# Half of the keys turned by VectorE in 32x32 blocks and moved by DMA; float32 products on column halves

## The chip, the cores and the metric

The kernel runs on one core of a Trainium2 chip. The metric is the device time of one execution in microseconds (us); lower is better.

## The reference

Two graph layers on x [4096, 512] with one adjacency matrix [4096, 4096] (int32). What matters here is layer 0, masked attention with 8 heads of 64 dimensions over all 4096 keys:

```python
q = x1.reshape(n, HEAD_SIZE, -1).transpose(1, 0, 2) * SCALE
k = x2.reshape(n, HEAD_SIZE, -1).transpose(1, 0, 2)
vv = v.reshape(n, HEAD_SIZE, -1).transpose(1, 0, 2)
scores = jnp.einsum('hnd,hmd->hnm', q, k)
scores = jnp.where(adj > 0, scores, NEG_FILL)
attn = jax.nn.softmax(scores, axis=-1)
out = jnp.einsum('hnm,hmd->hnd', attn, vv)
```

Its x1 is relu(layernorm(x)), and x + out goes on. Layer 1 takes, for each row, the mean over its first 64 neighbours, and two linear maps of 512x512 with leaky relus; the change does not touch it.

## The kernel before

`attention_inputs` normalizes x, turns the queries and writes them to a scratch tensor. `attention` is layer 0. `aggregate` is layer 1.

In `attention` a *step* is 256 query rows (two row blocks of 128) of one head: 128 steps, 16 a head; two steps are a pass of the loops (`p`), and `a` is the step's parity. A step has 16 *slots* (`i`), and every engine's program is the same list of slots. What a slot holds is set by lags, written out by hand: in each slot each engine does one piece of the newest step and pieces of older ones.

- Slot `i` on TensorE: two products of 512 keys of one row block (L405, queries in two halves, fp32r), then the transposes of the 256-key unit that is `T_LAG` = 19 slots old (L416, four of 128x128 for both row blocks), then the products with V of the unit `V_LAG` = 22 slots old (L434), two for each 128 keys: with the high and with the low part of the turned probabilities.
- VectorE: it adds the mask to the 512 scores and takes their maximum (L722), and makes the low part `pt_lo` by a subtraction (L499, `L_LAG` = 20). In head 0 it also turns the adjacency into masks (L150).
- ScalarE: it copies the turned probabilities out of PSUM as `pt_hi` (L522) and takes the exponentials, 1024 columns at a time (L531).
- A step's output in `po` holds the products with the high and low part of V in 128 rows; it is copied (L537), folded by a product with `fold` (L444) and scaled (L545).
- SP's queue issues the mask loads (L557), query loads (L562) and stores (L567), in one order. In head 0 it stores the masks that VectorE makes (L157). GpSimd splits queries, keys and values into high and low parts for the next head (L117 to L129, L630) and issues their DMAs.

Score products go to two PSUM buffers of 512 columns. TensorE waits with `ge(pe, s_msk, n - SBK + 1)` (L403) until the mask of the second last slot is done.

Of the kernel before, what the change touches and what calls it, by code (L numbers as in the profile page):

```python
# [31 lines left out]
EV = 8  # L32
T_LAG = CPS + 3
L_LAG = T_LAG + 1
V_LAG = T_LAG + 3
# [10 lines left out]
CPL, UPL = CPB // KL, UPS // KL  # L46
KW, VW = N // KC, NB // KC
assert UPS == CPS and UPS % EV == 0 and KC == CPB == SPH // 2
# [8 lines left out]
def passed(eng, sem):  # L57


    eng.sem_inc(sem, 1)  # L60


def build(nc, x, adj, x2t, v, wnb_t, bnb, wline_t, bline, out):
# [6 lines left out]
    v_scr = nc.dram_tensor("v_scr", (H - 1, P, NB, P), FR).ap()  # L70
    with ExitStack() as kernel_ctx:
# [3 lines left out]
        with ExitStack() as ctx:  # L75
# [3 lines left out]
            with ExitStack() as phase:  # L79
                layer_1 = [(wnb_t.rearrange("(k p) c -> p k c", p=P), weights[:, 0]),  # L80
                           (wline_t.rearrange("(k p) c -> p k c", p=P), weights[:, 1]),
                           (bnb, biases[:, 0, :]), (bline, biases[:, 1, :])]
                attention(nc, phase, common, adj, x2t, v, q_scr, mask_scr, k_scr, v_scr, att_scr, layer_1)
# [8 lines left out]
def shared_tensors(nc, ctx, weights):  # L92
# [10 lines left out]
    c.v_st = sb("v_st", [P, NB, P], FR)  # L103
# [8 lines left out]
    c.s_khi, c.s_ksplit, c.s_vhi, c.s_vsplit = (sem(f"s_{n}") for n in ("khi", "ksplit", "vhi", "vsplit"))  # L112
# [10 lines left out]


def split_values(pool, c, dst, raw, n):

    pool.tensor_copy(dst[:, :, 0:DH], raw).then_inc(c.s_vhi, 1)
    pool.wait_ge(c.s_vhi, n + 1)
    pool.tensor_tensor(dst[:, :, DH:], raw, dst[:, :, 0:DH].bitcast(F32), ALU.subtract).then_inc(c.s_vsplit, 1)  # L129
# [31 lines left out]
def attention_inputs(nc, ctx, c, x, adj, x2t, v, q_scr, mask_scr):  # L161
# [20 lines left out]
    v_raw = sb("v_raw0", [P, NB, DH], F32)  # L182
# [8 lines left out]
    s_v0 = [sem(f"s_v0{g}") for g in range(LK)]  # L191
# [11 lines left out]
    with nc.Block() as block:  # L203
# [39 lines left out]
        def _(act):  # L243
# [4 lines left out]
            values = v.rearrange("(t p) c -> p t c", p=P)  # L248
            for g in range(LK):
                blocks = slice(g * NB // LK, (g + 1) * NB // LK)  # L250
                act.dma_start(v_raw[:, blocks], values[:, blocks, 0:DH]).then_inc(s_v0[g], 16)
# [22 lines left out]
        def _(pool):  # L274
# [20 lines left out]
            pool.wait_ge(c.s_ksplit, KC)  # L295
            for q in range(KC):
                if q % (KC // LK) == 0:
                    pool.wait_ge(s_v0[q * LK // KC], 16)
                blocks = slice(q * VW, (q + 1) * VW)
                split_values(pool, c, c.v_st[:, blocks], v_raw[:, blocks], q)  # L300
# [21 lines left out]
def attention(nc, ctx, c, adj, x2t, v, q_scr, mask_scr, k_scr, v_scr, att_scr, layer_1):  # L322
# [9 lines left out]
    def sem(name):  # L332
# [3 lines left out]
    pr = [[sb(f"pr{a}{b}", [P, N], F32) for b in range(RB)] for a in range(2)]  # L336
    mask = c.mask
    k_raw = sb("k_raw", [P, KW], F32)
    v_raw = sb("v_raw", [P, VW, DH], F32)
    k_part = sb("k_part", [P, KW], FR)  # L340
    v_part = sb("v_part", [P, VW, P], FR)
    q_raw = sb("q_raw", [P, 2, ROWS], F32)
    q_st = sb("q_st", [P, 2, 2, ROWS], FR)
    pt_hi = sb("pt_hi", [P, EV, 2, ROWS], FR)
    pt_lo = sb("pt_lo", [P, EV, 2, ROWS], FR)
    o_sb = sb("o_sb", [P, 2, ROWS], F32)
    att_sb = sb("att_sb", [P, 2, RB, DH], F32)
    cmax = sb("cmax", [P, 2, RB, CPB], F32)
# [10 lines left out]
    s_qk, s_pv, s_msk, s_max, s_exp, s_t, s_hi, s_lo, s_o, s_fold, s_den, s_rden, s_att = (  # L359
        sem(f"s_{n}") for n in ("qk", "pv", "msk", "max", "exp", "t", "hi", "lo", "o", "fold", "den", "rden", "att"))  # L360
# [3 lines left out]
    s_kraw, s_vraw, s_kout, s_vout = (sem(f"s_{n}") for n in ("kraw", "vraw", "kout", "vout"))  # L364
# [8 lines left out]
    def part(p, i, lag):  # L373


        n = SLOTS * p + i - lag
        there = not isinstance(p, int) or 0 <= n < STEPS * UPS
        g = (i - lag) % SLOTS
        return n, g // UPS, g % UPS, g, there

    def slots(eng, slot):

        for i in range(SLOTS):
            slot(0, i)
        with eng.Fori(1, PAIRS) as p:
            for i in range(SLOTS):
                slot(p, i)
        for i in range(V_LAG + 4):
            slot(PAIRS, i)

    with nc.Block() as block:
        @block.tensor
        def _(pe):
            def slot(p, i, head=None):

                n, a, k, g, there = part(p, i, 0)
                if there:
# [3 lines left out]
                    if head is not None and i < CPB and ck % CPL == 0:  # L401
                        pe.wait_ge(s_k[ck // CPL], 16 * head)
                    ge(pe, s_msk, n - SBK + 1)  # L403
                    for half in range(2):
                        last = pe.matmul(ps[:, g % SBK, :], q_st[:, a, half, b * P:(b + 1) * P],  # L405
                                         c.k_st[:, ck * CW:(ck + 1) * CW], start=half == 0, stop=half == 1)
                    last.then_inc(s_qk, 1)
                n, a, u, g, there = part(p, i, T_LAG)
                if there:
                    if u % (UPS // PIECES) == 0:  # L410

                        pe.wait_ge(s_exp, exp_count(p, i, T_LAG, u // (UPS // PIECES)))
                    ge(pe, s_lo, n - TBK + 1)
                    for m in range(2):
                        for b in range(RB):
                            last = pe.matmul(pt[:, g % TBK, m, b * P:(b + 1) * P],  # L416
                                             pr[a][b][:, (2 * u + m) * P:(2 * u + m + 1) * P],
                                             c.ident[:, :], is_transpose=True, start=True, stop=True)
                    last.then_inc(s_t, 1)
                n, a, u, g, there = part(p, i, V_LAG)  # L420
                if there:
                    e = g % EV
                    if u == 0:

                        ge(pe, s_att, step_count(p, i, V_LAG) - 1)
                    if head is not None and i >= V_LAG and u % UPL == 0:
# [741 lines left out]
```

## Time and profile before

| | us |
|---|---|
| median of 3 runs (3849.09 to 3851.27) | 3849.96 |
| the profiled execution, its own time | 3850.93 |
| its span | 3849.3 |
| TensorE busy | 3699.7 (96%) |
| VectorE busy | 3426.3 (89%) |
| ScalarE busy | 2710.8 (70%) |
| TensorE's clock over the span, share of full | 0.989 |

The span is what the trace covers; the execution's own time is 1.6 us longer. In the timeline a matmul's end is modelled: rows of TensorE overlap, and instructions of one line that follow each other are merged into one row with a count (x4). A product of float32 (not fp32r) is two instructions in the trace.

### The profile page before, as it was taken

Reading aid. Unit: us, or ns where it says so; the run is one execution under the profiler, and the core shown is the slowest. Engines: PE = TensorE matmul, PEld = TensorE weight load, DVE = VectorE, ACT = ScalarE, POOL = GpSimd, SP = SyncE. Lnnn points to the kernel's source line nnn. Section 1 sums busy time; section 2 is a strip of 40 time slices with the busy share of each in tenths; the row PEclk is TensorE's granted clock in tenths of the full one; section 3 lists DMA queues with packets and bytes.
Section 4 is the critical chain, followed back from the end, with each engine's and each line's share of the span. In section 5 each row is a group of like instructions: output and inputs, shape, how many; then the busy total and the mean of one; then the engine's idle time right before and its main releaser. Section 6 shows DMA issues by size and latency. Waiting matters only on the chain. (4 is left out here: it accounts for less than half of the span.)

```text
span 3849.3 us, 85692 instructions
## 1 busy us (share of the span) xinstructions
PE 3699.7 (96%) x24832; PEld 3162.8 (82%) x24832; DVE 3426.3 (89%) x7544; ACT 2710.8 (70%) x4916; POOL 569.2 (15%) x894
## 2 busy tenths in 40 slices
PE   2799999999999999999999999999999899799999
PEld 1588899989998999899989989999999544577777
DVE  3699999999999999999999999999999666899996
ACT  2587788888888888888888888888888522444443
POOL 2122221121122112112221121221000000000000
PEclk9899999999999999999999999999999999899999
DMA  8888753344334333433443344334222233222221
GB/s 222 224 210 203 218 156 127 116 151 135 125 129 157 133 115 134 150 127 125 136 155 120 125 143 142 120 130 153 103 106 85 60 107 101 80 98 98 98 87 60
DMA packets 192263, 506.49 MB, mean 132 GB/s; under 512 B 57312, under 2 KB 98272, under 8 KB 155104
## 3 DMA queue, kind: packets, MB, share of 16 engines
q1 hardware_dynamic: 150912, 388.56, 29.2%
q0 software_dynamic: 36864, 114.32, 12.2%
q10 hardware_dynamic: 4448, 3.15, 0.4%
q8 instruction: 19, 0.31, 0.0%
q14 instruction: 20, 0.16, 0.0%
HBM read 443.02 MB, written 96.47 MB: 140 GB/s over the span
## 5 line engine op out<-in xcount | busy, mean ns | idle before, releaser
L522 ACT ACTIVATE pt_hi<-pt 128x512 fp32r<-128x512 f32 x2048 | 1216.8, 594 | 538.1 <-PE pt L416 521.7
L722 DVE CUSTOM_DVE_ANT_0 pr<-ps,mask 128x512 f32<-128x512 f32 x2048 | 1408.5, 688 | 160.0 <-PE ps L405 72.6
L499 DVE TENSOR_TENSOR pt_lo<-pt,pt_hi 128x512 fp32r<-128x512 f32 x2048 | 1402.6, 685 | 5.4 <-ACT pt_hi L522 5.3
L405 PE MATMUL ps<-k_st,q_st 128*128 128x512 f32 x4096 | 1302.2, 399 | 17.1 <-POOL q_st L625 9.5
L416 PEld LDWEIGHTS pt<-ident,pr 128*128 128x128 f32 x8192 | 1018.8, 140 | 274.8 <-ACT pr L531 0.9
L434 PE MATMUL po<-pt_hi,v_st 128*128 128x256 f32 x4096 | 1227.7, 322 | 8.4 <-DVE pt_lo L499 8.2
L416 PE MATMUL pt<-ident,pr 128*128 128x128 f32 x8192 | 1227.3, 272 | 0.7 <-ACT pr L531 0.7
L531 ACT ACTIVATE pr<-pr,nmax 128x1024 f32<-128x1024 f32 x1024 | 1168.7, 1141 | 14.0 <-DVE nmax L480 14.0
L434 PE MATMUL po<-pt_lo,v_st 128*128 128x256 f32 x4096 | 1058.8, 281 | 0.0
L434 PEld LDWEIGHTS po<-pt_hi,v_st 128*128 128x128 f32 x4096 | 774.0, 189 | 10.2 <-DVE pt_lo L499 10.0
L434 PEld LDWEIGHTS po<-pt_lo,v_st 128*128 128x128 f32 x4096 | 782.0, 191 | 0.0
L405 PEld LDWEIGHTS ps<-k_st,q_st 128*128 128x128 f32 x4096 | 631.6, 190 | 27.6 <-DVE cmax L722 14.9
L1125 PE MATMUL p_o<-y_hi,keep_t 128*128 128x512 f32 x1024 | 412.1, 402 | 0.3 <-ACT keep_t L1089 0.3
L1125 PE MATMUL p_o<-y_lo,keep_t 128*128 128x512 f32 x1024 | 400.6, 391 | 0.0
L1089 ACT ACTIVATE keep_t<-p_k 128x1024 fp32r<-128x1024 bf16 x128 | 131.4, 1026 | 265.9 <-PE p_k L1114 265.8
L623 POOL CAST q_st<-q_raw 128x256 fp32r<-128x256 f32 x128 | 52.1, 407 | 1687.7 <-DMA q_raw<-q_scr 1285.3
L1046 DVE TENSOR_TENSOR_SCAN seen<-edge 128x4096 bf16<-128x4096 bf16 x32 | 278.1, 8692 | 20.2 <-ACT edge L761 9.2
L948 PE MATMUL pl<-weights,ht 128*128 128x512 f32 x512 | 228.6, 600 | 0.0
L1125 PEld LDWEIGHTS p_o<-y_hi,keep_t 128*128 128x128 f32 x1024 | 192.9, 188 | 38.5 <-ACT keep_t L1089 0.5
L1125 PEld LDWEIGHTS p_o<-y_lo,keep_t 128*128 128x128 f32 x1024 | 192.9, 188 | 37.6
L531 ACT ACTIVATION_READ_ACCUMULATOR pr<-pr,nmax 128x1 f32 x1024 | 195.2, 191 | 0.0
L948 PEld LDWEIGHTS pl<-weights,ht 128*128 128x128 f32 x512 | 95.4, 191 | 110.1 <-issue 108.5
(83 smaller groups left out, 1972.0 us busy)
## 6 DMA issues: line engine op xcount, KB each, us to landing
mask<-mask_scr SPq DMA_DIRECT2D x225, 1024.0 KB, 5.0
weights<-in_adj POOLq DMA_DIRECT2D x32, 1024.0 KB, 9.6
mask_scr<-mask SPq DMA_DIRECT2D x64, 512.0 KB, 5.0
weights<-mask_scr SPq DMA_DIRECT2D x31, 1024.0 KB, 5.4
q_raw<-q_scr SPq DMA_DIRECT2D x256, 64.0 KB, 4.5
k_raw<-in_x2t POOLq DMA_DIRECT2D x112, 128.0 KB, 3.1
k_scr<-k_part POOLq DMA_DIRECT2D x56, 256.0 KB, 2.8
v_scr<-v_part POOLq DMA_DIRECT2D x56, 256.0 KB, 2.3
```

The costliest lines, as they stand in the source:

```text
L405: last = pe.matmul(ps[:, g % SBK, :], q_st[:, a, half, b * P:(b + 1) * P], c.k_st[:, ck * CW:(ck + 1) * CW], start=half == 0, stop=half == 1)
L416: last = pe.matmul(pt[:, g % TBK, m, b * P:(b + 1) * P], pr[a][b][:, (2 * u + m) * P:(2 * u + m + 1) * P], c.ident[:, :], is_transpose=Tru ...
L434: last = pe.matmul(po[:, a, 0:ROWS], c.v_st[:, 2 * u + m, :], src[:, e, m, :], start=(u == 0 and m == 0 and s == 0), stop=(u == UPS - 1 an ...
L499: dve.tensor_tensor(pt_lo[:, e], pt[:, g % TBK], pt_hi[:, e].bitcast(F32), ALU.subtract)\
L522: act.activation(pt_hi[:, e], pt[:, g % TBK], ACT.Copy).then_inc(s_hi, 1)
L531: act.activation(pr[a][b][:, cols], pr[a][b][:, cols], ACT.Exp, bias=nmax[:, a, b:b + 1], accum_out=rsum[:, a, b, piece:piece + 1]).then_i ...
L623: pool.tensor_copy(q_st[:, a, 0, :], q_raw[:, a, :]).then_inc(s_qhi, 1)
L722: return dve.tensor_tensor_reduce(out=out, in0=scores, in1=mask, scale=1.0, scalar=LOWEST, op0=ALU.add, op1=ALU.max, accum_out=top)
L948: last = pe.matmul(dst[:, b, :], ht[:, b, k, :], weights[:, n, k, :], start=k == 0, stop=k == KB - 1)
L1046: dve.tensor_tensor_scan(seen[:, :], edge[b][:, :], edge[b][:, :], 0.0, ALU.add, ALU.max)\
L1089: act.activation(keep_t[:, g % 2], p_k[:, g % 2], ACT.Copy).then_inc(s_kt, 1)
L1125: last = pe.matmul(p_o[:, i, :], keep_t[:, g % 2, m, :], y[:, G * g + m, :], start=(g == 0 and m == 0 and s == 0), stop=(g == NG - 1 and m ...
```

## The change

The 4096 keys of a step are taken in two ways. The first 2048 (two pieces of 1024): after the exponential VectorE transposes each 32x32 block in place (L494), and 16 DMAs a step on SP's queue move quadrants of 32 partitions, for both row blocks, so that keys lie on partitions (`ptx`). The last 2048: TensorE transposes as before, and ScalarE copies to `pt_sb`; there is no low part. The products with V are float32: the first half of the keys writes output partitions 0 to 63, the second 64 to 127, in turn, in 2 bursts of 16 a step. Scores are masked 1024 columns at a time, over two PSUM banks. V is laid out on the host in the order in which the keys then lie, and is not split any more.

```diff
-EV = 8
-T_LAG = CPS + 3
-L_LAG = T_LAG + 1
-V_LAG = T_LAG + 3
+QUADS = P // 32
+XPIECES = PIECES // 2
+QW = XPIECES * PW // QUADS
+TG = 2
+TGS = N // 2 // P // TG
+TRING = 8
+BURSTS = 2
+BK = N // 2 // P // BURSTS
+X_LAG = CPB + 1
+T_LAG = 3 * CPB
+V_LAG = T_LAG + 9
+V_STEP = CPS // BURSTS
...
-    SBK, TBK = 2, 4
-    ps = psum("ps", [P, SBK, CW])
-    pt = psum("pt2", [P, TBK, 2, ROWS])
+    ps = psum("ps", [P, 2, PW])
+    pt = psum("pt2", [P, 2, TG, ROWS])
...
@@ tensor, slot
-                    ge(pe, s_msk, n - SBK + 1)
+                    if i % 2 == 0:
+                        ge(pe, s_msk, CPS * p + i // 2 - 1)
...
-                    pe.wait_ge(s_lo, n + 1)
-                    for m in range(2):
-                        for s, src in enumerate((pt_hi, pt_lo)):
-                            last = pe.matmul(po[:, a, 0:ROWS], c.v_st[:, 2 * u + m, :], src[:, e, m, :],
-                                             start=(u == 0 and m == 0 and s == 0),
-                                             stop=(u == UPS - 1 and m == 1 and s == 1))
+                    if w == 0:
+                        ge(pe, s_att, 2 * p + q - 1)
+                        for piece in range(XPIECES):
+                            pe.wait_ge(s_xld[a][piece], X_DONE * p + X_DONE * ((q - a) // 2 + 1))
...
+                    pe.wait_ge(s_pt, 2 * TGS * p + TGS * q + GPB * (w + 1))
+                    for m in range(BK):
+                        x = BK * w + m
+                        pe.matmul(po[0:DH, a, 0:ROWS], c.v_st[:, 2 * BK * w + m, :],
+                                  ptx[:, a, :, :, 32 * x:32 * x + 32].rearrange("p b r n -> p (b r) n"),
+                                  start=x == 0, stop=x == BURSTS * BK - 1)
+                        last = pe.matmul(po[DH:P, a, 0:ROWS], c.v_st[:, 2 * BK * w + BK + m, :],
+                                         pt_sb[:, (GPB * w + m // TG) % TRING, m % TG, :],
+                                         start=x == 0, stop=x == BURSTS * BK - 1)
+                    last.then_inc(s_pv, 1)
...
@@ vector, slot
+                for b in range(RB):
+                    for piece in range(XPIECES):
+                        q, a, there = step_at(p, i, X_LAG + CPB * b + 2 * piece + 2)
+                        if there:
+                            cols = slice(piece * PW, (piece + 1) * PW)
+                            dve.wait_ge(s_expx, 8 * p + 4 * q + 2 * b + piece + 1)
+                            dve.transpose(pr[a][:, b, cols], pr[a][:, b, cols]).then_inc(s_xt, 1)
...
-                    dve.tensor_tensor(pt_lo[:, e], pt[:, g % TBK], pt_hi[:, e].bitcast(F32), ALU.subtract)\
-                        .then_inc(s_lo, 1)
...
@@ sync
+            def move_quadrants(p, a, piece):
+
+                sp.wait_ge(s_xt, 8 * p + 4 * a + 2 + piece + 1)
+                passed(sp, s_sp_passed)
+                if piece == 0:
+                    ge(sp, s_pv, 2 * BURSTS * p + BURSTS * a - BURSTS)
+                for quad in range(piece * QPP, (piece + 1) * QPP):
+                    for r in range(QUADS):
+                        sp.dma_start(ptx[32 * quad:32 * quad + 32, a, :, r, :],
+                                     pr[a][32 * r:32 * r + 32, :, quad * QW:(quad + 1) * QW])\
+                            .then_inc(s_xld[a][piece], 16)
...
+def step_at(p, i, lag):
+
+    q, rest = divmod(i - lag, CPS)
+    if rest or (isinstance(p, int) and not 0 <= 2 * p + q < STEPS):
+        return q, q % 2, False
+    return q, q % 2, True
```

The lags become 24 slots to the first transposes on TensorE (then every second slot), 33 and 41 to the two bursts, 44 to the output's copy and 46 to the fold. In the steady loop the order on TensorE, ahead of the products with V, is this before (`ps` scores, `pt` turned probabilities, `po` the output):

```order
L405 MATMUL ps<-k_st,q_st 128x512 [waits s_msk]
L405 MATMUL ps<-k_st,q_st 128x512
L416 MATMUL pt<-ident,pr 128x128 [waits s_lo]
L416 MATMUL pt<-ident,pr 128x128 x3
L434 MATMUL po<-pt_hi,v_st 128x256 [waits s_lo]
L434 MATMUL po<-pt_lo,v_st 128x256
L434 MATMUL po<-pt_hi,v_st 128x256
L434 MATMUL po<-pt_lo,v_st 128x256
```

and this now, from the last transposes ahead of a burst into it:

```order
L424 MATMUL pt<-ident,pr 128x128 [waits s_pt,s_exp_t]
L424 MATMUL pt<-ident,pr 128x128 x3
L403 MATMUL ps<-k_st,q_st 128x512 x2
L441 MATMUL po<-ptx,v_st 64x256 [waits s_pt]
L444 MATMUL po<-pt_sb,v_st 64x256
L441 MATMUL po<-ptx,v_st 64x256
L444 MATMUL po<-pt_sb,v_st 64x256
```

The products with V are no longer four in every slot but sixteen in every eighth, and nothing of the scores stands between them. On VectorE, in the steady loop, before (ISA is the mask with its maximum):

```order
L722 ISA pr,cmax<-ps,mask 128x512 [waits s_qk]
L722 ISA cmax 128x1
L498 REGISTER_ALU
L499 TENSOR_TENSOR pt_lo<-pt,pt_hi 128x512 [waits s_hi]
L54 REGISTER_ALU
L473 REGISTER_ALU [waits s_t]
```

and now, over four slots behind a burst:

```order
L731 ISA pr,cmax<-ps,mask 128x1024 [waits s_qk]
L731 ISA cmax 128x1
L493 REGISTER_ALU
L494 STREAM_TRANSPOSE pr<-pr 128x1024 [waits s_exp_x]
L479 REGISTER_ALU [waits s_t]
L731 ISA pr,cmax<-ps,mask 128x1024 [waits s_qk]
L731 ISA cmax 128x1
L493 REGISTER_ALU
L494 STREAM_TRANSPOSE pr<-pr 128x1024 [waits s_exp_x]
```

The block transposes stand between the second and third and between the third and fourth of every four masks; no subtraction is left.

## Rows read from the trace of the kernel before

**Rows 1.** The page's busy time, share of the span and instructions, by engine
```profile
PE 3699.7 (96%) x24832; PEld 3162.8 (82%) x24832; DVE 3426.3 (89%) x7544; ACT 2710.8 (70%) x4916; POOL 569.2 (15%) x894
```
**Rows 2.** Windows by stage: busy us of each engine, granted clock, DMA share, GB/s
```profile
300.00:400.00 100.00, 97.61 (x692) 87.37 (x691) 94.95 (x235) 77.31 (x148) 24.32 (x38) 0.98 0.80 201
...
1500.00:2000.00 500.00, 498.88 (x3642) 450.67 (x3642) 468.39 (x1155) 408.48 (x778) 100.08 (x159) 1.00 0.42 140
```
**Rows 3.** The queries' tile: the score products, ns min/median/max, first and last start
```profile
L405 PE MATMUL ps<-k_st,q_st x4096: 387/396/794, 118.9 to 3004.7; 128*128 128x512 f32 x196
```
**Rows 4.** Timeline of TensorE in one slot: start us, us, line, out<-in, count
```profile
2040.95 0.63 PE L405 MATMUL ps<-k_st,q_st 128*128 128x512 f32 x2
2041.42 0.60 PE L416 MATMUL pt<-ident,pr 128*128 128x128 f32 x4
2041.78 0.36 PE L434 MATMUL po<-pt_hi,v_st 128*128 128x256 f32 x1
2041.98 0.28 PE L434 MATMUL po<-pt_lo,v_st 128*128 128x256 f32 x1
...
2042.33 0.62 PE L405 MATMUL ps<-k_st,q_st 128*128 128x512 f32 x2
```
**Rows 5.** Timeline of VectorE in the same slot
```profile
2041.77 0.69 DVE L722 CUSTOM_DVE_ANT_0 pr<-ps,mask 128x512 f32<-128x512 f32 x1
...
2042.39 0.69 DVE L499 TENSOR_TENSOR pt_lo<-pt,pt_hi 128x512 fp32r<-128x512 f32 x1
2043.15 0.69 DVE L722 CUSTOM_DVE_ANT_0 pr<-ps,mask 128x512 f32<-128x512 f32 x1
```
**Rows 6.** Layer 1's float32 products: group by line, and timeline of weight loads
```profile
L948 PE MATMUL pl<-weights,ht 128*128 128x512 f32 x512 | 228.6, 600 | 0.0
...
3061.34 0.19 PEld L948 LDWEIGHTS pl<-weights,ht 128*128 128x128 f32 x1 [0.24 <-issue]
3061.77 0.19 PEld L948 LDWEIGHTS pl<-weights,ht 128*128 128x128 f32 x1 [0.24 <-issue]
```
**Rows 7.** Groups by line: VectorE on 4096 and 512 columns; busy us, mean ns
```profile
L1050 DVE SCALAR_TENSOR_TENSOR keep<-seen,edge 128x4096 bf16<-128x4096 bf16 x32 | 141.6, 4425 | 3.8
...
L1062 DVE SCALAR_TENSOR_TENSOR leaky<-mean 128x512 f32<-128x512 f32 x32 | 22.1, 692 | 2.3
```
**Rows 8.** Groups by line: transposes, ScalarE's copies and exponentials
```profile
L416 PE MATMUL pt<-ident,pr 128*128 128x128 f32 x8192 | 1227.3, 272 | 0.7 <-ACT pr L531 0.7
L522 ACT ACTIVATE pt_hi<-pt 128x512 fp32r<-128x512 f32 x2048 | 1216.8, 594 | 538.1 <-PE pt L416 521.7
L531 ACT ACTIVATE pr<-pr,nmax 128x1024 f32<-128x1024 f32 x1024 | 1168.7, 1141 | 14.0 <-DVE nmax L480 14.0
```
**Rows 9.** SP's mask loads (L557) and query loads (L562): issue, ns; landing, us
```profile
L557 SPq DMA_DIRECT2D mask<-mask_scr x224: 327/337/1229, 455.6 to 2961.3; - x112
...
DMA to landing us min/median/max: 4.6/5.0/13.2
...
L562 SPq DMA_DIRECT2D q_raw<-q_scr x256: 472/539/1596, 114.7 to 2962.4; - x128
...
DMA to landing us min/median/max: 2.1/4.5/10.8
```
**Rows 10.** Timeline early in head 0: a mask ends, the next scores' weights load
```profile
126.63 0.68 DVE L722 CUSTOM_DVE_ANT_0 pr<-ps,mask 128x512 f32<-128x512 f32 x1
...
127.38 0.30 PEld L405 LDWEIGHTS ps<-k_st,q_st 128*128 128x128 f32 x2 [0.31 <-DVE cmax L722]
```
**Rows 11.** Window with a mask load in flight, columns as in rows 2
```profile
2040.00:2045.00 5.00, 5.00 (x39) 4.55 (x38) 4.84 (x11) 3.93 (x8) 0.00 (x0) 1.00 0.74 249
```
**Rows 12.** The output's tile: ns min/median/max, first and last start
```profile
L545 ACT ACTIVATE att_sb<-po,rden x256: 301/308/372, 171.9 to 3027.8; 128x64 f32<-128x64 f32 x128
```

More of the change, by code:

```diff
@@ L190, in attention_inputs @@
     s_k0 = [sem(f"s_k0{g}") for g in range(LK)]
-    s_v0 = [sem(f"s_v0{g}") for g in range(LK)]
+    s_v0 = sem("s_v0")
     masks = c.masks
@@ L371, in attention, with score @@
     SLOTS = 2 * CPS
[L373 to L379, printed above, removed]
+    def score(p, i):
+        g = i % SLOTS
+        return SLOTS * p + i, g // CPS, g % CPS, not isinstance(p, int) or p < PAIRS
     def slots(eng, slot):
-        for i in range(SLOTS):
-            slot(0, i)
-        with eng.Fori(1, PAIRS) as p:
+        for p in range(2):
             for i in range(SLOTS):
                 slot(p, i)
-        for i in range(V_LAG + 4):
+        with eng.Fori(2, PAIRS) as p:
+            for i in range(SLOTS):
+                slot(p, i)
+        for i in range(TAIL):
             slot(PAIRS, i)
@@ L393, in _, with slot @@
         def _(pe):
-            def slot(p, i, head=None):
-                n, a, k, g, there = part(p, i, 0)
+            def slot(p, i, head=None, second=False):
+                n, a, k, there = score(p, i)
                 if there:
@@ L438, in slot @@
-                if i % CPS == 8:
-                    s, a, there = finished(p, i, 2)
-                    if there:
-                        pe.wait_ge(s_o, s + 1)
-                        for b in range(RB):
-                            last = pe.matmul(po[:, a, b * P:(b + 1) * P], o_sb[:, a, b * P:(b + 1) * P],
-                                             c.fold[:, :], start=True, stop=True)
-                        last.then_inc(s_fold, 1)
-            for i in range(SLOTS):
-                slot(0, i)
@@ L450, in _ @@
+            for p in range(2):
+                for i in range(SLOTS):
+                    slot(p, i)
+            with pe.Fori(2, SPH // 2) as p:
                 for i in range(SLOTS):
@@ L454, in _ @@
                     slot(SPH // 2 * h, i, head=h)
-                with pe.Fori(1, SPH // 2) as j:
+                for i in range(SLOTS):
+                    slot(SPH // 2 * h + 1, i, head=h, second=True)
+                with pe.Fori(2, SPH // 2) as j:
                     for i in range(SLOTS):
                         slot(SPH // 2 * h + j, i)
-            for i in range(V_LAG + 4):
+            for i in range(TAIL):
                 slot(PAIRS, i)
@@ L510, in _ @@
                     slot(p, i)
-            for i in range(V_LAG + 4):
+            for i in range(TAIL):
                 slot(PAIRS, i)
@@ L597, in _ @@
                     masks.store(sp, mask_scr, t, hf, t)
-            ahead(0, converting=True)
-            with sp.Fori(1, MASK_PAIRS - 1) as p:
+            for p in range(2):
+                ahead(p, converting=True)
+            with sp.Fori(2, MASK_PAIRS - 1) as p:
                 ahead(p, converting=True)
@@ L608, in _ @@
                 ahead(p)
-            for s in range(STEPS - 4, STEPS):
+            ahead(PAIRS - 1, prefetch=False)
+            for s in range(STEPS - BEHIND, STEPS):
                 store(s % 2, s)
```

266 lines of the change are left out of this document (126 added, 140 removed).

## The prediction, made before the changed kernel ran

> **What bounds the kernel now.** I read the page's busy shares first: TensorE 96%, VectorE 89%, ScalarE 70% [rows 1]. Two engines near full do not say which one sets the pace, so the next views are the windows by stage and the timeline of one slot. The windows say where the time lies: the attention runs with TensorE at 1.00 of its clock (the 2.4 GHz level) and DMA at 0.42 of its engines in the heads after the first, at 0.80 in head 0 [rows 2]. The first score product starts at 118.9 us, the last at 3004.7 [rows 3]: 2886 us for 128 steps, 22.5 us a step. That is the part the change rewrites. The mask loads begin half-way through step 14 (455.6 us) and the last stands at 2961.3, behind step 125 [rows 9], so head 0 takes (455.6 − 118.9)/14.5 = 23.2 us a step and the rest (2961.3 − 455.6)/111.5 = 22.47.
>
> A slot on TensorE [rows 4]: scores start at 2040.95, transposes at 2041.42, products with V at 2041.78, the next scores at 2042.33, so 1.38 us. Ends are modelled and overlap, so I use starts. Two scores merged into 0.63, of 0.396 each [rows 3], start 0.235 apart and take 0.47. Four transposes merged into 0.60, of 0.27 each [rows 8], start (0.60 − 0.27)/3 = 0.11 apart. Products with V start 0.117 apart (three from 2041.98 to 2042.33). Sixteen slots are 22.0 us, and the fold with what lies around it is the other 0.4: TensorE never waits. VectorE in the same slot: 0.62 from a mask's start to the subtraction, 0.69 for the subtraction, then 0.07 of wait [rows 5]. So TensorE is the bound, with VectorE 0.07 us behind it in every slot, and only a change that relieves both can gain.
>
> **The change, part by part, per step.**
>
> TensorE loses 32 of 64 transposes: 32 × 0.11 = 3.5 us. The 64 products with V at 0.117 (7.5 us) go; 32 float32 products of 256 columns come. Their price is read from layer 1: 256 products written in the code are 512 instructions, and weight loads of a 512-column product start 0.43 us apart [rows 6]. So 256 columns are 0.215 us an instruction, two a product, 16 products a burst: 6.9 us one after the other, 3.4 if the two column halves run side by side. The trace of before holds no product on half the columns, so these are the two bounds. I take 3.6 (all pairs together, and one 0.215 at the edge alone), nearest the lower one: the code alternates the halves, no two neighbours share columns or output partitions, and no operand of one comes from the other. This is the choice on which the sign rests; the high end is a rival. The Trainium skill, TensorEngine Tiling, Key Properties, says that tiles operate independently (the low end), and also that a change of tiling mode drains the engine, which speaks against this change: four changes a step. An instruction here is in flight some 0.16 us past the next one's start (0.28 − 0.117) [rows 4], so by that rule an estimate is 4 × 0.16 × 128 = 82 us more, 3787 us in place of the sum below. No run here shows it yet.
>
> VectorE loses 16 subtractions (16 × 0.69 = 11.0 us). Masks become 8 of 1024 columns. From 512 to 4096 columns an operation grows from 692 to 4425 ns [rows 7], 1.04 ns a column, so 1024 cost 0.69 + 0.53 = 1.22 us, and the next instruction starts after 1.15. Four block transposes of 1024 columns are new; nothing like them is in the trace. Bounds: 0.69 each (if two columns pass at once) and 2.3 (half speed); I take 1.22, the one-pass rate. VectorE's sum: 8 × 1.15 + 4 × 1.22 = 14.1 us and a few small ones.
>
> ScalarE: 8 exponentials at 1.14 and 8 copies at 0.59 instead of 16 [rows 8], and 1.0 for the output (two of 0.31 [rows 12] and one copy): 14.9 us. Both leave the bound. TensorE's own sum: 16 × 0.47 + 3.5 + 7.2 + 0.4 = 18.6.
>
> But none of these sums is the step, because work is now lumped. A burst holds up the scores behind it while VectorE has only the masks of the two score buffers to do. Half a step, hand over hand: burst 3.6; scores and transposes of the next 1024 keys 0.47 + 0.44 + 0.47 = 1.38; to the mask 0.35 (scores start 2042.33, mask 2043.15, less 0.47) [rows 4, 5]; mask 1.15; block transpose 1.22; second mask 1.22, which frees the buffer for the scores ahead of the next burst; 0.07 back to TensorE (mask from 126.63 for 0.68, load at 127.38) [rows 10]; these scores 1.38. Sum 10.37, so **20.75 us a step**. The fold (0.4), the denominator (0.3), the row maximum and the last mask of the half lie beside this chain: TensorE has 1 us of slack at the third chunk, VectorE 2.7 us during the burst. If that cover goes, at most 0.7 comes back. ScalarE (7.5 us a half) has slack as well: transposes of a step wait for exponentials three slots older, about 1 us earlier.
>
> The moves: 16 DMAs a step on SP's queue, 128 KB each. In my frame the block transposes of the second row block end at 7.7 and 10.1 us. SP issues at 0.34 to 0.54 us each [rows 9]; with 0.54, 16 take 8.6, and landing takes 2.1 to 5.0; I take 3. End: 7.7 + 8.6 + 3 = 19.3, and the burst that needs them is at 20.75. So they cost nothing, with 1.4 us to spare. What stands behind them on SP is the next mask load, 9 us late, needed a whole step later; query loads and stores have a step as well. On GpSimd the split of V goes (only the next head waits for it): nothing. V's reload at a head's end has eight slots: nothing.
>
> Sum over heads 1 to 7: 112 × (22.47 − 20.75) = −193 us.
>
> Head 0: DMA is busy 0.80 of 23.2 us, 18.6 us a step. The moves add 2 MB; the best rate seen is 249 GB/s at a share of 0.74 [rows 11], 336 GB/s at full, so 6.2 us. 24.8 us of work will not fit in 20.75; I take 26 a step, 16 × 2.8 = +45. Ends: 20.75 (−39) if it overlaps better than the shares say, 30 (+109).
>
> Tail: now 3004.7 to the last output at 3027.8 [rows 12], 23 us. New: mask and exponentials 4, block transpose 1.2, moves 12, two bursts 7, fold and output 2, some 26: +3. The 819 us behind it are the same instructions. Start: V's load shrinks, but queries set the first product: 0.
>
> Against the profiled execution's own time, 3850.9 us (span 3849.3): 3850.9 − 193 + 45 + 3 = 3706; the median of the runs shown is 1 us less, so **3705 us**.
>
> **The rivals.** Each 0.1 us a step is 11 us. With head 0 as above the kernel is even at a step of 22.05.
>
> *The halves take turns.* A burst is then 6.9, the step 20.75 + 2 × 3.3 = 27.35: 112 × 4.88 + 16 × 4.15 = +613, 4466 us. It is slower from a burst of 4.25 us on. For it: an array that was full in every product so far has shown no two products at once; against it: the code's alternation.
>
> *The moves come late.* The burst waits for both pieces, so the step is 7.7 + M, M the time from the first issue to the last landing; it turns slower at M = 14.4. For it: 1 MB of mask over 128 partitions lands in 5.0 us, with 13.2 the longest [rows 9]; moves write 32 partitions at a time, and at half the mask's rate 2 MB are 4 × (5.0 − 2.1) + 2.1 = 13.7 us. Against it: the queue is clear when they start. With M = 16, step 23.7 and head 0 at 28: +138 + 77, 4068 us. The Trainium skill, SBUF — State Buffer, Door 1, puts 32 partitions on 8 of 16 ports. By its rate an estimate is 9.6 us for 2 MB, which would still be in time; only the half rate taken from the rows makes it tight.
>
> *The order eats the gain.* Hand-overs of 0.35 and 0.07 at more places than I counted, or the fold in the chain: step 21.9 to 22.3, 3830 to 3880 us.
>
> *It does better.* Block transposes at 0.69 and bursts of 3.4: 19.3 us a step, 3545 us.
>
> **How the numbers follow.** The forecast with its better variant 0.57 (3550 to 3800 us), the order 0.08, late moves 0.17, halves in turn 0.18. The range is 3550 to 4100: it leaves out the halves in turn and little else. A measurement here can tell 0.2% (8 us) from no change. Faster: the forecast, half of the order and a part of late moves, 0.65; same 0.03; slower 0.32.
>
> **What would show it.** Right: weight loads of L441 and L444 with starts 0.1 us apart in a burst of 3.4 to 4 us; TensorE idle once a half step behind L731; block transposes at 1.2 us; no wait on ptx in heads 1 to 7, and DMA near full in head 0 with a step of 25 us or more. Wrong: bursts near 7 us; TensorE waiting for DMA ptx before a burst in every step; block transposes far from 1.2; ScalarE on the chain.

## The result and the profile after

The changed kernel takes 3934.1 us (median of 4 runs, 3921.8 to 3939.4) against 3849.7 for the kernel before: a ratio of 1.0215, 95% interval 1.0197 to 1.0234. It is slower by 84 us, where 145 us faster was forecast. The stated range, 3550 to 4100 us, holds the result only because it took in late moves, a rival. The profiled execution took 3932.2 us (span 3930.6), 81.3 more than before's.

The page's busy line and the two windows of [rows 1, 2], after the change:

```profile
PE 3462.8 (88%) x20736; PEld 2321.9 (59%) x20736; DVE 2610.7 (66%) x3960; ACT 2193.3 (56%) x3892; POOL 414.6 (11%) x654
```
```profile
300.00:400.00 100.00, 72.90 (x426) 46.95 (x426) 58.56 (x97) 49.26 (x95) 13.70 (x22) 0.89 0.94 231
1500.00:2000.00 500.00, 459.06 (x2974) 305.98 (x2972) 329.83 (x544) 324.22 (x610) 72.76 (x115) 0.99 0.78 217
```

All engines do less, as forecast, and TensorE, full in heads 1 to 7 before, is busy 459 of 500 us. In head 0 it is busy 73 of 100, with the DMA engines at 0.94. So the question is what TensorE waits for. Timeline of TensorE in a steady step: the scores, a burst (16 rows of each of its lines), and the next scores:

```profile
2209.86 0.73 PE L403 MATMUL ps<-k_st,q_st 128*128 128x512 f32 x2
...
2211.41 0.43 PE L441 MATMUL po<-ptx,v_st 128*64 128x256 f32 x1
2211.42 0.43 PE L444 MATMUL po<-pt_sb,v_st 128*64 128x256 f32 x1
2211.68 0.38 PE L441 MATMUL po<-ptx,v_st 128*64 128x256 f32 x1
2211.68 0.38 PE L444 MATMUL po<-pt_sb,v_st 128*64 128x256 f32 x1
...
2214.70 0.38 PE L441 MATMUL po<-ptx,v_st 128*64 128x256 f32 x1
...
2215.02 0.73 PE L403 MATMUL ps<-k_st,q_st 128*128 128x512 f32 x2
```

The two column halves do run side by side: starts 0.01 us apart, a pair every 0.215 us, 3.61 us a burst (3.6 forecast). Here is the same place one step later, where the burst comes late:

```profile
2231.91 0.72 PE L403 MATMUL ps<-k_st,q_st 128*128 128x512 f32 x2
2233.37 0.42 PE L441 MATMUL po<-ptx,v_st 128*64 128x256 f32 x1 [0.75 <-DMA ptx<-pr]
```

And in head 0. TensorE is idle for 5.9 us before the burst, and in it pairs start 0.43 us apart (two of them from 310.72 to 311.57) until 315.84; this burst takes 6.3 us. The window below it (columns as in rows 2) has the granted clock at 0.50, the lower level of 1.2 GHz:

```profile
310.25 0.68 PE L441 MATMUL po<-ptx,v_st 128*64 128x256 f32 x1 [5.89 <-DMA ptx<-pr]
...
310.72 0.63 PE L441 MATMUL po<-ptx,v_st 128*64 128x256 f32 x1
...
311.57 0.63 PE L441 MATMUL po<-ptx,v_st 128*64 128x256 f32 x1
```
```profile
310.20:315.80 5.60, 5.55 (x26) 3.22 (x28) 0.00 (x0) 0.00 (x0) 0.00 (x0) 0.50 1.07 252
```

SP's queue shows the moves that it waits for (start, time to issue), and the moves' own line gives issue (ns) and landing (us):

```profile
2198.21 10.48 SPq L584 DMA_DIRECT2D ptx<-pr  x16
...
2219.41 11.33 SPq L584 DMA_DIRECT2D ptx<-pr  x16
```
```profile
L584 SPq DMA_DIRECT2D ptx<-pr x2048: 585/600/2123, 140.7 to 3094.6; - x187
...
DMA to landing us min/median/max: 2.3/2.4/10.5
```

At a change of head TensorE stands still in another place, in front of the first scores, at five of seven changes. At the end of head 0 it is 10.9 us, until K's load lands; at the four others it is 7.1 to 8.1 us, with no data named:

```profile
932.80 0.79 PE L403 MATMUL ps<-k_st,q_st 128*128 128x512 f32 x1 [8.09 <-issue]
```

I took the start of each step's first score product from the trace, and two more numbers from each step's moves. Medians, in us after the first scores of the step in which the moves start (the last landing is counted from the next step's first scores, as is the burst that wants it); "even" is for the moves that share the queues with GpSimd's key loads, those of every second step of heads 1 to 6; in head 7, where GpSimd loads no keys, these land as early as the others, 12.2 to 12.3 us after the first issue:

| kernel | step | moves start | issue | landed, odd / even | burst wants them |
|---|---|---|---|---|---|
| the change | 21.13 | 9.6 | 10.5 | 0.6 / 2.1 | 1.6 |
| two slots later (e1) | 21.11 | 6.7 | 10.5 | -2.2 / -0.6 | 3.8 |
| four bursts, two slots later (e8) | 19.61 | 5.7 | 10.5 | -1.7 / -0.1 | 2.9 |

The 9.6 is for even moves. Odd ones start at 10.3 in the change, as the burst in front of them came late.

Where the 81.3 us came from, by sums of these periods (111 of them in heads 1 to 7): the steady step is 21.13 against 22.45, -146; every second step of heads 1 to 6 is 0.5 to 1.2 longer, now and then 2 or more, +34; three steps at each change of head are long (the last or first step of a head at 28.5 to 30 us, the third at 24.7 to 29.2), +109; before had 4 us of its own at these changes; head 0 takes 451 us in place of 368, +83; the end and the rest +5. Sum +81. In head 0 thirteen bursts wait 5.8 to 8.5 us each for the moves, 83 us in all.

### The profile page after: what moved, and what is told of

Its sections match the earlier page's. It is cut to its first block and busy times, and to the rows that moved or that the text cites. A ratio compares the mean times of both kernels' runs of the same rounds, so it can differ in the third digit from the quotient of the medians.

```text
span 3930.6 us, 67797 instructions
## 1 busy us (share of the span) xinstructions
PE 3462.8 (88%) x20736; PEld 2321.9 (59%) x20736; DVE 2610.7 (66%) x3960; ACT 2193.3 (56%) x3892; POOL 414.6 (11%) x654
## 5 line engine op out<-in xcount | busy, mean ns | idle before, releaser
L731 DVE CUSTOM_DVE_ANT_0 pr<-ps,mask 128x1024 f32<-128x1024 f32 x1024 | 1234.6, 1206 | 1051.8 <-PE ps L403 975.8
L403 PE MATMUL ps<-k_st,q_st 128*128 128x512 f32 x4096 | 1413.3, 437 | 179.1 <-DVE cmax L731 88.9
L536 ACT ACTIVATE pt_sb<-pt 128x512 f32<-128x512 f32 x1024 | 607.9, 594 | 1018.2 <-PE pt L424 1005.8
L441 PE MATMUL po<-ptx,v_st 128*64 128x256 f32 x4096 | 992.2, 398 | 163.8 <-DMA ptx<-pr 110.3
L444 PE MATMUL po<-pt_sb,v_st 128*64 128x256 f32 x4096 | 992.5, 398 | 0.0
L441 PEld LDWEIGHTS po<-ptx,v_st 128*64 128x64 f32 x4096 | 564.6, 143 | 543.9 <-issue 256.4
L494 DVE STREAM_TRANSPOSE pr<-pr 128x1024 f32<-128x1024 f32 x512 | 635.0, 1240 | 3.1 <-ACT pr L527 3.1
L424 PE MATMUL pt<-ident,pr 128*128 128x128 f32 x4096 | 616.0, 273 | 2.6 <-ACT pr L527 2.1
L424 PEld LDWEIGHTS pt<-ident,pr 128*128 128x128 f32 x4096 | 507.4, 142 | 126.0 <-ACT pr L527 2.3
L444 PEld LDWEIGHTS po<-pt_sb,v_st 128*64 128x64 f32 x4096 | 564.8, 143 | 0.0
```

The source lines that it names most:

```text
L403: last = pe.matmul(ps[:, i // 2 % 2, i % 2 * CW:(i % 2 + 1) * CW], q_st[:, a, half, b * P:(b + 1) * P], c.k_st[:, ck * CW:(ck + 1) * CW], ...
L424: last = pe.matmul(pt[:, g % 2, m, b * P:(b + 1) * P], pr[a][:, b, key:key + P], c.ident[:, :], is_transpose=True, start=True, stop=True)
L441: pe.matmul(po[0:DH, a, 0:ROWS], c.v_st[:, 2 * BK * w + m, :], ptx[:, a, :, :, 32 * x:32 * x + 32].rearrange("p b r n -> p (b r) n"), star ...
L444: last = pe.matmul(po[DH:P, a, 0:ROWS], c.v_st[:, 2 * BK * w + BK + m, :], pt_sb[:, (GPB * w + m // TG) % TRING, m % TG, :], start=x == 0, ...
L494: dve.transpose(pr[a][:, b, cols], pr[a][:, b, cols]).then_inc(s_xt, 1)
L536: act.activation(pt_sb[:, g % TRING], pt[:, g % 2], ACT.Copy).then_inc(s_pt, 1)
```

## The experiments

Theory A: the loss is the moves landing after the burst wants them. Rivals: bytes, SP's issue time, TensorE's instructions, or one of the parts that I had assumed. e2 to e7 and e15 were timed once each; the four executions of the change lie within 18 us.

**e1: both bursts two slots later.**
```diff
-V_LAG = T_LAG + 9
+V_LAG = T_LAG + 11
```


> V_LAG is T_LAG + 11 in place of T_LAG + 9: both bursts of a step stand two slots later, the fold and the output behind them. The same instructions and bytes. Theory A (in every place of the loss the moves land after the burst wants them): the burst now wants them 2.6 us later. In the even steps of heads 1 to 6 the wait of 0.6 us goes (35 us over all), at a head's third step 3.4 to 5.9 us shrink by 2.6 (18 us), at the head's change 7 to 8 us shrink by 2.6 (18 us), head 0 gains between 0 and 2.6 us a step (0 to 39). Time 3825 to 3865 us, clearly below the change and about equal to the kernel before. Rival B (the DMA engines are full there, in bytes): head 0 keeps 29.8 us a step and the time is 3870 to 3890. Rival C (the instruction fetch of the longer loop body stands at the head's change): the stalls of 7 to 8 us in front of the first scores of a head stay whole. Rival D (VectorE's first mask over the same columns waits for the moves too, one slot behind the old burst, so that only a slot is won): 3880 to 3910.

3747.4 us (ratio to before 0.973, interval 0.971 to 0.974): 187 us less than the change from one number, more than any theory had. The waits of even steps are gone, a change of head costs 1 to 2 us, head 0 takes 404 (its bursts still wait, 31 us in all, and K's load 10). The timeline of a steady step, which starts at 1606.19, shows why it is more than 2.6 us of margin:

```profile
1610.02 0.43 PE L441 MATMUL po<-ptx,v_st 128*64 128x256 f32 x1
...
1613.62 0.73 PE L403 MATMUL ps<-k_st,q_st 128*128 128x512 f32 x2
```
```profile
1612.85 10.49 SPq L584 DMA_DIRECT2D ptx<-pr  x16
```

The burst is wanted 2.2 us later (3.8 instead of 1.6), and the moves also start 2.9 us earlier (6.7 instead of 9.6): the scores of slot 3, their mask and their block transpose used to stand behind the burst, and now stand ahead of it. Rival D is out. One thing besides the moves changed: the stalls with no data named are gone too (e4 and e5 look at these).

**e2 and e3: cheaper moves.** e2 moves the same 2 MB a step in two DMAs without the permutation, e3 makes 2 of the 16 moves.
```diff
@@ e2, sync
-                for quad in range(piece * QPP, (piece + 1) * QPP):
-                    for r in range(QUADS):
-                        sp.dma_start(ptx[32 * quad:32 * quad + 32, a, :, r, :],
...
+                sp.dma_start(ptx[:, a, :, 2 * piece:2 * piece + 2, :],
+                             pr[a][:, :, piece * PW:(piece + 1) * PW].rearrange("p b (r n) -> p b r n", n=QW))\
@@ e3, sync
+                sp.dma_start(ptx[64 * piece:64 * piece + 32, a, :, piece, :],
+                             pr[a][32 * piece:32 * piece + 32, :, 2 * piece * QW:(2 * piece + 1) * QW])\
```


> The 16 moves of a step (128 KB, 32 partitions each) become 2 DMAs of 1 MB over all 128 partitions: the same 2 MB, without the permutation of quadrants, so the attention output is not the reference's. Theory A1 (SP's issue time makes the moves late: 16 times 0.66 us): moves are done some 6 us after the second block transpose instead of 12; no wait for ptx in heads 1 to 7, all steps 21.1 us but for the loads at a head's change; head 0 at 25 us a step or less; 3934 - 35 - 35 - 70 = some 3790 us. Rival B1 (bytes: the queues and the DMA engines are full): head 0 stays at 28 us a step or more, the head's change keeps 7 us, and the time is 3880 or more.

> Only 2 of the 16 moves of a step are made (0.25 MB of 2), so the burst reads stale quadrants and the attention output is not the reference's. This prices the moves as a whole. Theory A: heads 1 to 7 run at 21.1 us a step with no wait for ptx, head 0 falls to the 21 to 23.5 us that the kernel before had there (its other DMA traffic is the same), and the time is 3934 - 35 - 50 - 40 - 105 = some 3700 us. Rival C (instruction fetch): the stalls in front of a head's first scores stay at 7 us: 3750. Rival E (the block transposes and bursts themselves cost it in head 0, or the clock): head 0 stays above 26 us.

e2 took 3750.4 us, 40 under the 3790 expected; e3 took 3702.8. In e2 the last landing is 8.0 to 9.4 us after the first issue (12.2 to 13.7 in the change), no burst waits for it in any stage, and heads 1 to 7 run at 21.13 with 1 to 3 us at a change of head. e2 changes the shape of the moves as well as their count; but in the change only 1.7 to 3.2 us stand behind the last issue, so it is SP's issue time that makes them late in heads 1 to 7. Head 0 takes 399 us: 52 of its 83 are gone, and the 31 that stay are the bytes. They don't hold up the bursts, but the adjacency loads, for which VectorE waits. The first line is for head 0 before, the second for e2 (waiting <- awaited: us, times, longest):

```profile
DVE mask L150 <- DMA weights<-in_adj: 12.6, 6, 4.6
```
```profile
DVE mask L159 <- DMA weights<-in_adj: 54.2, 9, 12.0
```

In e3 head 0 takes 358 us, ten less than before, and every step behind it 21.13. That e3 is within 3 us of the predicted 3705 is luck: against the forecast its head 0 is 55 us shorter, its 112 other steps are 0.38 us longer each (43 us), and it starts 6 us later, as it first fills `ptx` with zeros.

**e4 and e5: no reloads; one loop.** e4 leaves out the loads of the next head's keys and values; e5 also gives TensorE one loop body for heads 1 to 7 in place of three.
```diff
@@ e4, gpsimd, next_head; in the same way for v_st
-                    pool.dma_start(c.k_st[:, g * w:(g + 1) * w],
...
+                    pool.sem_inc(s_k[g], 16)
@@ e5, tensor
-            with pe.Fori(2, SPH // 2) as p:
+            with pe.Fori(2, PAIRS) as p:
                 for i in range(SLOTS):
                     slot(p, i)
-            with pe.Fori(1, H) as h:
...
```


> The loads of the next head's keys and values into k_st and v_st are left out (their semaphores are raised by hand at the same points), so heads 1 to 7 use head 0's keys and values. All moves stay. Theory A (K's 2 MB and V's 1 MB stand in the same DMA engines as the moves at a head's change): the long steps 15 or 0 and 2 of each head fall to 21.1 to 21.7 us, 105 us less, some 3825 us. Rival C (instruction fetch): step 2 falls to 21.5 but the step before the first scores of a head stays 7 to 8 us longer: some 3880 us.

> As the run without reloads, and TensorE's code for heads 1 to 7 is one loop of a pair of steps (no copies of the body for a head's first two pairs, no waits on the key and value loads). Moves as in the change. Rival C (the jump back to the outer loop waits for instructions): the waits of 3.3 to 4.6 us in front of a head's first scores, which that run still had in five of seven heads, go, the packets of the instruction queue fall from 59 to some 20, and the time falls by 15 to 30 us against its 3871, to 3840 to 3856. Theory A (moves alone): they stay in the place of the burst, 3865 to 3875.

3871.0 and 3828.9 us: the reloads are worth 63, the one loop 42 more. e4 lies between its two expectations, e5 below both of its own. In e4 the third step of a head falls to 21 to 25 us, but waits of 3.3 to 4.6 us in front of five heads' first scores stay; in e5 they are gone. So a part of the stall is the jump of TensorE's code from one head's inner loop back to the outer one, at which it waits for instructions. The instruction queue's line (packets, MB, share) in the change and in e5 (e4 has 59 packets):

```profile
q8 instruction: 57, 0.93, 0.1%
```
```profile
q8 instruction: 15, 0.25, 0.0%
```

**e9: the one loop alone**, in the change as it is.
```diff
@@ tensor
-                    if head is not None and not second and i < CPB and ck % CPL == 0:
-                        pe.wait_ge(s_k[ck // CPL], 16 * head)
+                    if loads and i < CPB and ck % CPL == 0:
+                        pe.wait_ge(s_k[ck // CPL], 16 * (p >> 3))
...
-            with pe.Fori(1, H) as h:
...
+            with pe.Fori(SPH // 2 + 1, PAIRS) as p:
```

> The change with nothing moved (V_LAG is T_LAG + 9, two bursts, all moves and reloads), but TensorE's code for heads 1 to 7 is one loop over pairs, as in the run without reloads, with the waits on the key and value loads computed from the pair's number. Theory (the 7 to 8 us in front of a head's first scores have two causes side by side, the jump that waits for instructions and the last moves of the head, which land 6 us after the next step's start): the stall moves from the scores to the burst of the same step and stays 5 to 6 us, so the time falls only by 5 to 40 us, 3895 to 3930. Rival (the instructions alone make the head's change): 7 times 7.5 = 50 us or more less, 3880 or below.

3922.0 us (1.0179, 1.0162 to 1.0197): 12 us less, as the theory had it, and little more than the spread. The stall at a change of head now stands in front of the burst (at the end of head 0 still in front of the scores, 14.6 us, until K's load lands):

```profile
1294.73 0.69 PE L441 MATMUL po<-ptx,v_st 128*64 128x256 f32 x1 [5.68 <-DMA ptx<-pr]
```

Two causes lay side by side there, and removing one shows the other. K's loads (2 MB), the mask loads and the moves of the same stretch hold each other up: in the change the last move near 930 us lands 9.8 us after its issue, and in e5, without K's and V's loads, the first step of heads 2 to 7 takes 21.1 us (29 to 30 in e9).

**e6: the halves in turn.** Both products of a pair write the same half, but for the first of a step.
```diff
-                                  start=x == 0, stop=x == BURSTS * BK - 1)
-                        last = pe.matmul(po[DH:P, a, 0:ROWS], c.v_st[:, 2 * BK * w + BK + m, :],
+                                  start=x == 0, stop=False)
+                        low = x == 0
+                        last = pe.matmul(po[DH:P, a, 0:ROWS] if low else po[0:DH, a, 0:ROWS],
+                                         c.v_st[:, 2 * BK * w + BK + m, :],
...
-                                         start=x == 0, stop=x == BURSTS * BK - 1)
+                                         start=low, stop=low or x == BURSTS * BK - 1)
```

> Both products of a pair write the same 64 partitions of po (so both stand on the same half of the array's columns; only the first pair of a burst keeps the other half, and the two sums are mixed, so the attention output is not the reference's). The same count of products and weight loads. Theory (in the change the two halves run side by side): the burst grows from 3.6 to 6.7 to 7.0 us, the steady step from 21.1 to 27.4 to 27.9, head 0 stays near 30, the time is 4480 to 4560 us. Rival (the array does one product at a time in either form and the records of the change mislead): the burst and the time stay, 3934.

4587.8 us; the steady step is 27.59, 6.46 more: 3.2 us a burst. (The output is still the reference's, other than expected: the fold adds the two halves.) A step's two bursts take 6.6 and 7.05 us, with one instruction every 0.215 us (each row is two):

```profile
1499.99 0.59 PE L441 MATMUL po<-ptx,v_st 128*64 128x256 f32 x2
1500.43 0.59 PE L445 MATMUL po<-pt_sb,v_st 128*64 128x256 f32 x2
```

The step fits; the total is above its range, since in e6 a change of head keeps 7 to 9 us (5.2 to 6.7 of them in front of the first scores, with no data named), for which I had allowed nothing. The forecast's choice on which the sign was to rest was right.

**e7: one slot later.**
```diff
-V_LAG = T_LAG + 9
+V_LAG = T_LAG + 10
```

> V_LAG is T_LAG + 10: both bursts stand one slot later, behind the scores of slots 2 and 10, and still ahead of those of slots 3 and 11. The shift by two slots brought 187 us where I had expected 70 to 109. Theory A2 (its larger part is that the scores, the mask and the block transpose of slot 3 no longer stand behind the burst, so the moves start 2.7 us earlier in the step, 7.3 us instead of 10.05 behind its first scores): one slot moves only the end of the wait, by 1.3 us, and the start of the moves stays at some 10 us. The waits of the even steps go (35 us), those at a head's change and third step shrink by 1.3 (20 us), head 0 by 0 to 1.3 a step (0 to 20): 3860 to 3885. Rival A1 (only the later want counts, and the loss feeds on itself below a threshold): half or more of the gain is there with one slot, 3750 to 3840.

4039.8 us. Both expectations missed: the steady step is 22.97. A mask takes the scores of two slots, 2 and 3; a burst between them makes VectorE wait for the second half of its input (3.8 to 4.1 us behind a burst, 2.9 to 3.2 in the change). So a burst belongs behind an odd slot here, and e7 doesn't part the theories.

**e12 and e13: two slots later, with the moves held back**, to part the earlier start of the moves from the later place of the burst.
```diff
@@ sync, move_quadrants, ahead of piece 0; e13 has 3 in place of 4
+                if piece == 0 and not (isinstance(p, int) and 2 * p + a + 1 >= STEPS):
+                    sp.wait_ge(s_msk, CPB * (2 * p + a + 1) + 4)
+                    passed(sp, s_sp_passed)
```


> The shift by two slots, with its moves held back by hand: SP waits for the fourth mask of the step, which ends 10.5 us behind the step's first scores, so the moves start there and not at 6.7 us (in the change they started at 9.6). The burst still wants them at 3.8 us of the next step (1.6 in the change). Theory A2 (the shift won by both, 2.9 us of earlier start and 2.3 us of later want): the steady steps stay at 21.1 (landing 1.6 and 3.3 us after the next step's start, just in time), the waits at a head's change and at its third step come back in part, 2 to 4 us each, and head 0 gets longer: 3780 to 3840. Rival A1 (the later want alone did it): within 15 us of 3747. Rival A3 (the start alone did it): 3900 or more, as in the change.

> As the held run, but SP waits for the third mask of the step (10.5 us behind the step's first scores), not the fourth (12.8). The moves start at 10.6 us: 1.0 later than in the change, 3.9 later than with the shift alone; the burst wants them at 3.8 us of the next step, 2.2 later than in the change. If lateness against the want is what counts, whichever side it comes from, this has 1.2 us more margin than the change: landing 1.7 (odd) and 3.3 us (even) behind the next step's start, so the steady steps stay at 21.1, the waits at a head's change and third step stay at 3 to 5 us, head 0 at 28 to 31: 3830 to 3890. Rival A1 (the later want alone does it): within 15 us of 3747. Rival A3 (the start alone does it): 3934 or more.

e12 took 4056.6 us (1.0525): I had misread which mask ends at 10.5, the moves began at 13.6 (even) and landed 4.1 to 5.6 us into the next step, too late for a burst at 3.8 us. It tells that lateness costs wherever the burst stands. e13 took 3846.5 us (0.9986, 0.9976 to 0.9995), in the range expected: start at 10.8, 1.2 us later than in the change, and still 88 us faster, so a later place of the burst gives about half of e1's gain without an earlier start, and A1 and A3 both fall. Not all of that half need be the moves: e13, like e1, has none of the stalls with no data named in front of a head's first scores, and e9 put those at 12 us. In both VectorE's masks also wait for the moves, as they overwrite the columns that are read (276 us in e12, 98 in e13).

**e8, e10, e11, e14: four bursts.**
```diff
@@ e8
-V_LAG = T_LAG + 9
+V_LAG = T_LAG + 11
-BURSTS = 2
+BURSTS = 4
@@ e11, on e10 (the loop of e9); left out of the next head's first pair
                 queries(1, SPH * h + SPH + 1)
+                queries(0, SPH * h + SPH + 2)
                 w = NB // KL
```


> V_LAG as in the two-slot shift, and BURSTS is 4: four bursts of 8 products, four slots apart, in place of two of 16. The same products. The half-step chain holds one burst of 3.6 while VectorE has one mask to do; with bursts of 1.85 VectorE works while TensorE bursts. Theory (the steady step is the hand-over chain of PE and DVE): the step falls from 21.1 towards the larger engine sum, TensorE's some 18.6 to 19.5 us, heads 1 to 7 gain 1.2 to 2.2 us a step, 135 to 245 us: 3505 to 3615, if the moves hold (their start in the step is then earlier too, but the step that they have is shorter). Rival (SP's 16 moves take 10.5 us to issue and 2 to 5 to land; the shorter step makes them late again, as does the burst that now stands in front of the second block transpose): 3650 to 3760. Rival (every burst pays its entry and exit of 0.2 to 0.4 us, which eats the gain): 3740 to 3760.

> Four bursts two slots later, with the one loop on TensorE. Here the moves land in time, so the waits of 6.6 to 7.5 us in front of the first scores of five heads are the jump alone: they go, 35 us less (less what K's loads keep, which land in the same stretch), 3610 to 3630. Rival (they are K's loads, under another name): 3645 to 3655.

> As the run before it, and GpSimd converts the queries of a head's third step before it waits for the last bursts to reload V, not behind that. The wait of 2.95 us in front of that step's scores goes: 6 times 3 = 18 us less than the run before it, 3592 to 3612. Rival (the wait is for V or for the moves): no change.

> The last of the four-burst runs (one loop on TensorE, queries first) with V_LAG back at the change's T_LAG + 9. The moves are wanted at 1.6 us of the next step again, and the burst in front of their block transpose is there again but half as long (1.85 us), so they start near 7.7 us. The step of 19.6 leaves them 19.6 - 7.7 + 1.6 = 13.5 us, against 12.2 (odd) and 13.8 (even) needed: the even steps are late by 0.3, the head's change and third step by 5 to 6 us, head 0 at 28 to 30. Time 3611 + 15 + 60 + 50 = 3710 to 3770. Rival (with four bursts the place is of no account): 3600 to 3630.

| | us | ratio to before, interval |
|---|---|---|
| e8: four bursts, two slots later | 3652.1 | 0.948 (0.947 to 0.950) |
| e10: and one loop | 3623.2 | 0.940 (0.938 to 0.942) |
| e11: and queries first | 3611.5 | 0.937 (0.935 to 0.939) |
| e14: e11 with the bursts at the old place | 3764.4 | 0.978 (0.976 to 0.980) |

The step falls to 19.61, so bursts and masks now overlap better. e8 misses its main range and lands in that of late moves, but not for that reason: its moves are in time in the steady steps (table above), and 6.6 to 7.5 us stand in front of a head's first scores at five changes of head. e10 takes these away (29 us), e11 the wait of 3.1 us for queries, of which 2 us come back a step later (12 us instead of 18); K's loads still hold a head's first step by 2 to 4 us. e14 gives 153 us back: with the old place the even steps are 0.6 to 1.9 us longer, a head's first step takes 28 to 29 us again and head 0 takes 440. But e14 is also 158 us below e9, which has the same place and the same loop: 12 of these are the queries, the rest is the size. So size and place were each worth some 150 us or more, and by these sums either alone would have turned the loss into a gain. e11 is the version to keep, 6.3% under the kernel before.

**e15: two bursts, four slots later.**
```diff
-V_LAG = T_LAG + 9
+V_LAG = T_LAG + 13
```

> The change with V_LAG at T_LAG + 13, four slots later (behind the scores of slots 5 and 13). The moves start at 6.7 us or before and are wanted at 6.4 us of the next step. Theory (once the moves land in time, more lag buys nothing: head 0 is bound by bytes, the heads' changes by K's loads): 3735 to 3755, as with two slots. Rival (VectorE's second mask over the same columns now waits for the second piece of the moves instead): slower than 3755. Rival (the even steps and heads' changes still lose): faster than 3735.

3664.3 us, faster than the theory had, though not for the rival's reason. The steady step itself falls to 20.15: when a burst starts VectorE still has two block transposes and a mask to do, where e1 has a mask and one block transpose, and its wait for scores behind the burst is 1.9 us in place of 2.8. So e1's place was not the best for the chain either.

## Why the prediction was wrong, by its own steps

- *The burst, 3.6 us:* right (3.61; 6.6 and 7.05 with the halves in turn, e6). The Trainium skill, TensorEngine Tiling (Array Packing), Key Properties, says that tiles operate independently; the trace agrees. It also says that a change of mode drains the engine; here that can be 0.16 us a burst at most: the first pair of a burst to the second takes 0.27 and the last to the scores 0.32 instead of 0.215. The estimate by that rule had 0.32 a burst.
- *Block transpose 1.22, mask 1.22:* right (1.24 and 1.21).
- *The steady step, 20.75:* 21.13. The step went into the group of scores and transposes, 1.57 us in place of 1.38 a half step (2220.41 to 2221.98). That term gives -146 instead of -193.
- *The moves, "they cost nothing, with 1.4 us to spare":* **the step that failed.** The start was right (9.6 less the burst's 1.6 is 8.0; 7.7 forecast). 16 issues take 10.5 us, not 8.6 (0.66 a move; I took 0.54 from query loads), and landing 1.7 (odd) to 3.2 (even), not 3. That makes the end 20.2 in one step and 21.7 in the next of 21.13: a spare of 0.9, then a wait of 0.6. This alone is only 34 us. But I worked it out for a steady step with clear queues alone. Where something else stands in the queues, the moves take 16.4 to 21.2 us at changes of head and 18.8 to 20.3 in head 0, and nothing was left to absorb it.
- *V's reload "nothing", and K's at what it cost before:* wrong, +109 with the jump. I asked whether the reloads are in time, not what they do to the moves beside them.
- *Head 0, +45:* +83. The bytes were sized about right (e2, in time, costs 31). The rest is the bursts' wait, with the burst at the lower clock behind it, and 10.9 us until K's first reload lands. I compared the sum of bytes with the step, but the moves have only the stretch from their first issue to the burst.
- *Tail, +3:* +6 (29.3 us from the last scores to the last output, not 26).
- *The rival "moves come late"* had the right mechanism and its rule, step = 7.7 + M, even at M = 14.4. M is 12.2 to 13.7 in the steady steps, where it hardly binds, and over 16 at changes of head and in head 0. I had priced it as one M everywhere. Half the mask's rate (13.7) was not the reason, as issue alone takes 10.5. The Trainium skill, SBUF — State Buffer, Door 1, puts 32 partitions on 8 of 16 ports; the forecast's estimate by its rate, 9.6 us, is below the issue time, so no run here shows this limit.

Not settled: why the same TensorE loops fetch instructions again in the change, e4, e6, e7 and e8 (47 to 66 packets) and not in e1, e2, e3, e12, e13 and e15 (21). So a part of what these six gained on the change may be the jump, 12 us by e9 and 29 by e10. One loop removes it in every case tried.

## What to carry to other kernels

A step that is "in time by 1.4 us" is not free: list every other transfer that shares its engines in any stage, and check the margin at the worst, and what a wait does to the clock behind it. When work is gathered into a burst, look at what it pushes back that starts a long transfer: here a constant of the schedule, moved by two slots, was worth 187 us, more than the 146 that the steady step had gained. The size of the bursts was worth nearly as much. And when two stalls lie side by side, removing one tells nothing until the other is gone.

## What the runs showed of the hardware

Two float32 products on the two halves of the array's columns take the time of one (3.61 us for 16 pairs, against 7.05 one after the other). A DMA of 32 partitions of 2 x 2 KB costs SP's queue 0.60 us, 0.66 from one to the next (1 MB of mask takes 0.35), so sixteen are 10.5 us even where each lands in 2.3, and up to 13.6 in head 0. The burst behind a wait of 5.9 us ran its first 5.6 us at a granted clock of 0.50 (0.43 us a pair), so it took 6.3 us instead of 3.6. The stall at a jump to the outer loop was 7 to 8 us in the change and in e7, and 3.3 to 4.6 in e4, without the reloads.
